# Gate and up columns of a half-filled chunk in one stationary operand: a shared SwiGLU network

**Profiler page.** How to read it: one execution, slowest core, us unless ns; L and a number is a source line. 1 busy time by engine, 2 the same in 40 slices (tenths; PEclk the granted TensorE clock), 3 DMA queues, 4 the chain that set the end, 5 groups by cost and what they waited for, 6 DMA issues and landing times. The chain is left out here.

```text
span 3537.2 us, 63832 instructions
## 1 busy us (share of the span) xinstructions
PE 3045.8 (86%) x18869; PEld 1684.4 (48%) x18948; DVE 2642.8 (75%) x4773; ACT 1560.0 (44%) x2096; POOL 968.5 (27%) x1132
## 2 busy tenths in 40 slices
PE   5884499999998989999899996675599999799998
PEld 3552133332332333333333323554488888677777
DVE  4885888887887878878788833877477777566666
ACT  1442066666665656666566673111244444211111
POOL 1775001111111111011110113777323232333332
PEclk8997599999999999999999997665799999899999
DMA  2775301111111121111211103553545454422222
GB/s 66 189 205 154 83 18 49 49 51 41 39 46 50 47 54 31 45 50 45 54 33 46 36 7 99 173 160 134 173 151 163 150 162 151 132 90 89 89 89 71
DMA packets 384983, 315.04 MB, mean 89 GB/s; under 512 B 111724, under 2 KB 371288, under 8 KB 384728
## 3 DMA queue, kind: packets, MB, share of 16 engines
q1 hardware_dynamic: 372440, 278.31, 27.2%
q0 software_dynamic: 12288, 33.57, 2.8%
HBM read 194.27 MB, written 116.92 MB: 88 GB/s over the span
## 5 line engine op out<-in xcount | busy, mean ns | idle before, releaser
L867 ACT ACTIVATE probs<-ps_s 128x1024 f32<-128x1024 f32 (+3 forms) x1280 | 1077.7, 895 | 734.7 <-PE ps_s L1015 733.9
L892 DVE TENSOR_REDUCE piece_rest<-ps_m 128x1 f32<-128x512 f32 (+3 forms) x1296 | 800.4, 665 | 128.9 <-PE ps_m L989 89.6
L892 DVE TENSOR_REDUCE piece_late<-ps_m 128x1 f32<-128x512 f32 (+3 forms) x944 | 594.6, 676 | 86.7 <-PE ps_m L989 45.2
L847 POOL TENSOR_SCALAR_AFFINE_SELECT probs<-probs 128x256 f32<-128x256 f32 x512 | 205.0, 406 | 1602.7 <-ACT probs L867 1597.6
L1015 PE MATMUL ps_s<-q_st,k_st 98*128 98x512 bf16 (+7 forms) x2560 | 604.6, 354 | 44.7 <-issue 24.8
L989 PE MATMUL ps_m<-k_st,q_st 48*128 48x512 bf16 (+5 forms) x3328 | 522.2, 322 | 126.3 <-DMA q_st<-qk_parts 47.5
L1031 PE MATMUL ps_o<-probs,vs 128*32 128x512 f32 (+3 forms) x5120 | 607.5, 547 | 14.1 <-POOL probs L847 6.1
L989 PEld LDWEIGHTS ps_m<-k_st,q_st 48*128 48x128 bf16 (+2 forms) x3328 | 199.4, 97 | 786.9 <-DVE piece_rest L892 340.7
L1015 PEld LDWEIGHTS ps_s<-q_st,k_st 98*128 98x128 bf16 (+1 forms) x2560 | 200.1, 99 | 331.1 <-issue 116.6
L1745 ACT ACTIVATE act_g<-ps_g 128x512 f32<-128x512 f32 x117 | 69.9, 597 | 279.7 <-PE ps_u L1837 279.7
L2029 ACT ACTIVATE act_g<-ps_g 128x512 f32<-128x512 f32 x96 | 57.1, 595 | 295.9 <-PE ps_u L2129 244.6
(11 more groups left out here) (228 smaller groups left out, 5057.2 us busy)
## 6 DMA issues: line engine op xcount, KB each, us to landing
qk_parts<-parts SPq DMA_DIRECT2D x128, 192.0 KB, 2.8
k_st<-qk_parts SPq DMA_DIRECT2D x768, 32.0 KB, 1.8
q_st<-qk_parts SPq DMA_DIRECT2D x768, 32.0 KB, 1.8
x_r<-expert_rows SPq DMA_DIRECT2D x39, 512.0 KB, 4.5
expert_made<-made SPq DMA_DIRECT2D x39, 512.0 KB, 2.9
x_in<-in_L_attn_x_dram SPq DMA_DIRECT2D x32, 512.0 KB, 4.7
v_ones<-v_out SPq DMA_DIRECT2D x64, 256.0 KB, 4.7
vs<-v_ones SPq DMA_DIRECT2D x64, 256.0 KB, 3.5
```

The source lines that it names most:

```text
L847: pool.affine_select(out=block_now, in_=block_now, compare_op=ALU.is_ge, fill=0.0, base=0, pattern=[[0, 2], [1, P]], channel_multiplier=-1 ...
L867: act.activation(probs[:, u % PSLOTS, 2 * pair:2 * pair + 2, j * P:ST], ps_s[:, pair, :, j * P:ST], ACT.Exp, scale=SCALE).then_inc(exp_don ...
L892: v.tensor_reduce(dst, ps_m[:, bank, 0:n * w].rearrange("p (n w) -> p n w", n=n), AX.X, ALU.max) \
```

**Starting point.**

- time, median of 3 runs: 3543.25 us (3541.63 to 3543.59)
- the profiled execution's own time: 3538.94 us
- its span in the profile: 3537.2 us
- mean granted TensorE clock: 0.921
- TensorE matmul busy, whole span: 3045.8 us (86%)
- stretch 3200 to 3300 us (shared stage): PE, DVE, ACT, POOL busy: 90.96, 67.63, 15.74, 41.48 us of 100, clock 0.98
- `up` matmuls of the shared stage (L2129): 6 groups of 192, 74.9 to 77.9 us busy each
- `down` matmuls (L2140): 3 groups of 384, 107.7 to 112.1 us busy each
- idle of PE before L2140, until DVE hid_low L2073: 36.2 us in 41 waits, longest 2.3 us

**Reference program.**

```python
def _swiglu_mlp(x, wg, wu, wd):
    return jax.nn.silu(x @ wg) * (x @ wu) @ wd
...
y = jnp.einsum('te,etd->td', combine, expert_out).astype(x.dtype)
y = y.reshape(identity.shape)
return y + _swiglu_mlp(identity, sw_gate, sw_up, sw_down)
...
x = x + gb * _L0_ffn_ref(h, gate_w, w_gate, w_up, w_down, sw_gate, sw_up, sw_down)
```

**Modification.** The sixth chunk's stationary operand (`wg`, chunk 5) holds 64 gate columns and, in place of zeros, the last 64 up columns. One pass of six matmuls gives the gate in partitions 0 to 63 of `ps_g` and the up projection in partitions 64 to 127. ScalarE reads the lower half and writes its silu to partitions 64 to 127; VectorE works on the upper 64 partitions; the 64 rows of `sw_down` lie in the upper partitions of `wd`'s last chunk and zeros in the lower ones. `wu` has five chunks instead of six. The padding of `wg` and `wu` by GpSimd is gone, the weight loads by SyncE are five instead of four and no longer wait for the padding.

```diff
--- before.py
+++ after.py
@@ -1877,6 +1877,8 @@
 
     NC = -(-FS // P)
     full = FS // P
+    HALF_CHUNK = FS - full * P
+    UPPER = slice(P - HALF_CHUNK, P)
     GS = 3
     PICKS = TOPK * TPS
     with ExitStack() as ctx:
@@ -1892,10 +1894,10 @@
         gb, weight, made_at = C["gb"], C["weight"], C["made_at"]
 
         wg = sb("sg_w", [P, DC, NC * P])
-        wu = sb("su_w", [P, DC, NC * P])
+        wu = sb("su_w", [P, DC, full * P])
         wd = sb("sd_w", [P, NC, D])
         wg_p = [sb(f"sg_{part}", [P, DC, NC * P], F32R) for part in PARTS]
-        wu_p = [sb(f"su_{part}", [P, DC, NC * P], F32R) for part in PARTS]
+        wu_p = [sb(f"su_{part}", [P, DC, full * P], F32R) for part in PARTS]
         wd_p = [sb(f"sd_{part}", [P, NC, D], F32R) for part in PARTS]
         h2_p = [sb(f"h2_{part}", [P, 2, DC, ST], F32R) for part in PARTS]
         h2 = sb("h2_5", [P, 2, DC, ST])
@@ -1940,17 +1942,17 @@
         summed = sem("p5_summed")
         gated_done = sem("p5_gated")
         stored = sem("p5_stored")
-        W_DMAS = 4
+        W_DMAS = 5
 
         block = ctx.enter_context(nc.Block())
 
         @block.sync
         def _(sp):
-            sp.wait_ge(padded, 3)
             sp.dma_start(wg[:, :, 0:FS], sw_gate.rearrange("(c p) f -> p c f", p=P)).then_inc(w_in, 16)
-            sp.dma_start(wu[:, :, 0:FS], sw_up.rearrange("(c p) f -> p c f", p=P)).then_inc(w_in, 16)
+            sp.dma_start(wg[:, :, FS:NC * P], sw_up.rearrange("(c p) f -> p c f", p=P)[:, :, full * P:FS]).then_inc(w_in, 16)
+            sp.dma_start(wu[:, :, :], sw_up.rearrange("(c p) f -> p c f", p=P)[:, :, 0:full * P]).then_inc(w_in, 16)
             sp.dma_start(wd[:, 0:full, :], sw_down[0:full * P, :].rearrange("(j p) n -> p j n", p=P)).then_inc(w_in, 16)
-            sp.dma_start(wd[0:FS - full * P, full, :], sw_down[full * P:FS, :]).then_inc(w_in, 16)
+            sp.dma_start(wd[UPPER, full, :], sw_down[full * P:FS, :]).then_inc(w_in, 16)
 
             def load(u, slot):
                 sp.wait_ge(h2_done, u + 1)
@@ -1978,11 +1980,8 @@
 
         @block.gpsimd
         def _(pool):
-            for w in (wg, wu):
-                pool.memset(w[:, :, FS:NC * P], 0.0).then_inc(padded, 1)
-            pool.wait_ge(padded, 2)
-            pool.memset(wd[FS - full * P:P, full, :], 0.0).then_inc(padded, 1)
-            pool.wait_ge(padded, 3)
+            pool.memset(wd[0:P - HALF_CHUNK, full, :], 0.0).then_inc(padded, 1)
+            pool.wait_ge(padded, 1)
             pool.sem_inc(out_done, 2)
 
             def gather(u, slot):
@@ -2026,12 +2025,16 @@
                     for i in range(NC):
                         act.wait_ge(gu_done, u * NC + (i + 1))
                         act.wait_ge(product, u * NC + (i + 1))
-                        act.activation(act_g[:, i % 2, :], ps_g[:, i % 2, :], ACT.Silu).then_inc(silu_done, 1)
+                        if i < full:
+                            act.activation(act_g[:, i % 2, :], ps_g[:, i % 2, :], ACT.Silu).then_inc(silu_done, 1)
+                        else:
+                            act.activation(act_g[UPPER, i % 2, :], ps_g[0:HALF_CHUNK, i % 2, :], ACT.Silu) \
+                                .then_inc(silu_done, 1)
                         if i == 2 and not (last and slot):
                             high_rows(u + 1, 1 - slot, it + (1 + slot))
 
             act.wait_ge(w_in, 16 * W_DMAS)
-            act.wait_ge(padded, 3)
+            act.wait_ge(padded, 1)
             for src, dst in ((wg, wg_p), (wu, wu_p), (wd, wd_p)):
                 act.activation(dst[0][:, :, :], src[:, :, :], ACT.Copy).then_inc(w_high, 1)
             high_rows(0, 0, 1)
@@ -2063,14 +2066,16 @@
 
             def hidden(u, i):
                 n = u * NC + i
+                part, up_now = (slice(0, P), ps_u) if i < full else (UPPER, ps_g)
                 v.wait_ge(silu_done, n + 1 + 2)
                 v.wait_ge(hid_done, n + 1)
-                v.tensor_tensor(hid_f[:, i % 2, :], act_g[:, i % 2, :], ps_u[:, i % 2, :], ALU.mult).then_inc(product, 1)
+                v.tensor_tensor(hid_f[part, i % 2, :], act_g[part, i % 2, :], up_now[part, i % 2, :], ALU.mult) \
+                    .then_inc(product, 1)
                 v.wait_ge(product, n + 1 + 2)
                 v.wait_ge(down_done, n + 1)
-                v.tensor_copy(hid[0][:, i % GS, :], hid_f[:, i % 2, :]).then_inc(hid_high, 1)
+                v.tensor_copy(hid[0][part, i % GS, :], hid_f[part, i % 2, :]).then_inc(hid_high, 1)
                 v.wait_ge(hid_high, n + 1)
-                v.tensor_tensor(hid[1][:, i % GS, :], hid_f[:, i % 2, :], hid[0][:, i % GS, :], ALU.subtract) \
+                v.tensor_tensor(hid[1][part, i % GS, :], hid_f[part, i % 2, :], hid[0][part, i % GS, :], ALU.subtract) \
                     .then_inc(hid_done, 1)
 
             def low_rows(u, slot):
@@ -2124,7 +2129,7 @@
             def up(u, i, slot):
                 pe.wait_ge(silu_done, u * NC + (i + 1))
                 pe.wait_ge(product, u * NC + (i + 1))
-                for w, dst in ((wg_p, ps_g), (wu_p, ps_u)):
+                for w, dst in ((wg_p, ps_g), (wu_p, ps_u))[0:2 if i < full else 1]:
                     for k, (c, (a, b)) in enumerate((c, parts) for c in range(DC) for parts in PRODUCTS):
                         last = pe.matmul(dst[:, i % 2, :], w[a][:, c, i * P:(i + 1) * P], h2_p[b][:, slot, c, :],
                                          start=(k == 0), stop=(k == DC * len(PRODUCTS) - 1))
```

**Effect.** Change in run time: -0.19%.

| | before | after |
|---|---|---|
| time, median of 14 runs each | 3543.0 us (3539.16 to 3545.16) | 3535.64 us (3533.03 to 3539.34) |
| ratio after to before | | 0.9981, 95% interval 0.9973 to 0.9989 |
| span of the profiled execution | 3537.2 us | 3531.6 us |
| mean granted TensorE clock | 0.921 | 0.921 |

The ratio stands for 6.7 us less (3.9 to 9.6 us); it is not the quotient of the two medians, which differ by 7.4 us. The forecast was 3539.5 us, 3.7 us less than the median known then.

The account below looks back on a forecast made before the run. Rounds bound by a chain of loads, splits, VectorE's hid_low and chunk 4's down product, not TensorE's chunk 5; 1.37 us each for first and last subtile, 0.74 less part of a DMA issue, 0.3: together 3.7, giving 3539.5 us, range 3534 to 3543.

Parts of the forecast that it names:

- In the looped subtiles the saving becomes a longer wait of about 1.56 us: Shared network's loop: TensorE, without six chunk 5 matmuls (1.37 us), waits about 1.56 us for hid_low before chunk 4's down product.
- 64 partitions instead of 128 shorten nothing on ScalarE and VectorE: Chunk 5's work on ScalarE and VectorE: still 512 columns a row, so half the partitions save no time.
- So the looped subtiles give nothing: Looped subtiles of the shared network: the round's chain goes through hid_low, not chunk 5, so removed matmuls save nothing there.
- First and last subtile run behind TensorE, 1.37 us each: First and last of sixteen subtiles: TensorE sets their time, so the removed matmuls save 1.37 us in each.
- The stage's start gains 1.0 us: loads issued 0.74 us earlier, a smaller su_low 0.3 us: Shared stage's start: weight loads skip the fills' wait, 0.74 us less part of a DMA issue; su_low shrinks, 0.3 us.
- The way to slower: the longer wait lets the clock fall in every round, some 26 us: Fifteen rounds: longer wait drops TensorE's clock, twelve matmuls slow in each, some 26 us added, 3566 us; slower given 0.04.

**Why the forecast got the direction right and its size too small.**

The change saves 6.7 us (3.9 to 9.6), not 21.9 us, because its six matmuls a subtile, 1.37 us, lie off the chain that sets a round of the loop. With the same six matmuls taken from chunk 0 in place of chunk 5, and nothing else changed, the kernel took 3521.98 us against 3543.67 us, by the ratio of the runs 21.3 us less; taken from chunk 5 alone, 3534.21 us, 8.9 us less. TensorE does the same work in both. What the change saves comes from the first subtile (0.9 us in the profiles), the last (1.39 us) and from rounds in which TensorE's clock falls; at the stage's start it loses 1.75 us.

Point by point:

- *In the looped subtiles the saving becomes a longer wait of about 1.56 us.* It does so in rounds with a full clock: TensorE's wait for hid_low ahead of the down product of chunk 4 went from 0.19 to 1.57 us, and these rounds take 27.5 to 28.6 us before and 27.6 to 28.6 us after.
- *64 partitions instead of 128 shorten nothing on ScalarE and VectorE.* Right: the product of silu and up projection takes 0.69 us on 64x512 and 0.68 us on 128x512, the silu 0.59 and 0.60 us.
- *So the looped subtiles give nothing.* This is the step that failed. It was read from one undisturbed round. In three of the fourteen rounds of the profile before, the granted clock stood at 0.50 for some microseconds, and just there TensorE worked through chunk 5: in one of them its passes took 2.56 and 1.56 us instead of 1.39 and 1.37. In all three the wait for hid_low vanished, and the round took 29.50 to 29.80 us. After, a round with such a fall takes 28.30 to 28.59 us. The slack of 1.57 us pays for the fall. The other profiles say the same: fifteen such rounds of three kernels with both passes in every chunk (the kernel before and two that change only its weight loads) take 29.33 to 30.29 us, mean 29.64; seven of two kernels with one pass in chunk 5 (the changed one, and the one that only leaves out this chunk's up pass) 28.09 to 28.60 us, mean 28.37. That is 1.27 us for each fall. With 3, 7 and 5 falls in the profiles of those three kernels it is an estimated 4 to 9 us a run, 3.8 us for three falls; the fourteen rounds of the two profiles, with three falls in each, differ by 2.61 us, as the eleven rounds without a fall took 1.05 us longer after. The Trainium skill, "TensorE: Matmul & The Clock Gate", Part 1, has the array at 1.2 GHz when cold and at 2.4 GHz when warm; the trace's levels of 0.50 and 1.00 agree.
- *First and last subtile run behind TensorE, 1.37 us each.* Right for the last (1.39 us). The first gave less: from the end of chunk 0's matmuls to the first add it took 27.95 us instead of 28.89, 0.94 us less, as with one pass in chunk 5 the down product of chunk 4 waits for VectorE there too. The two profiles differ by 1.69 us from the first split of h2 to the first add, but 0.75 us of that is the clock, which let chunk 0's matmuls take 5.16 us in one execution and 4.41 us in the other.
- *The stage's start gains 1.0 us: loads issued 0.74 us earlier, a smaller su_low 0.3 us.* Wrong in sign: from the stage's start to the first split of h2 it took 18.60 us instead of 16.85. su_low did shrink, from 1.75 to 1.48 us. The earlier issue alone was worth 0.1 to 0.35 us: with only the loads' wait for the fills taken out of the kernel before, the stretch took 16.50 us, against 16.60 to 16.85 us in three kernels that wait, and from the first issue to ScalarE's first split it took 9.98 us instead of 9.34 to 9.58. The load of 64 up columns alone, in pieces of 256 bytes, put into the kernel before, brought the stretch to 18.40 us. The Trainium skill, "DMA: Bandwidth & Descriptors", section Specifications, wants transfers of at least 512 bytes for full rate. The trace goes that way: these pieces took 18 ns each, 14 bytes per ns, those of 2560 bytes 117 ns, 22 bytes per ns. But 256 pieces of 18 ns are, by estimate, only 0.3 us over the 16 DMA engines, and the run also issues one load more, so that what made its 1.2 to 1.8 us is not shown. What else holds up the changed kernel's start (12.34 us from the first issue to the first split, 11.13 us with the narrow load alone) is open: the weight load issued last landed 10.51 us behind the first issue, and ScalarE began 1.83 us later without a wait that the trace shows.
- *The way to slower: the longer wait lets the clock fall in every round, some 26 us.* Not seen: three of fourteen rounds before and three after, and the fallen ones no longer cost anything that stands out. That the clock falls without the change, in rounds whose cost the change takes away, was missing from the forecast; the profile before showed it as a mean clock of 0.98 from 3200 to 3300 us.

So the forecast's sum of 3.7 us lacked a term of some 4 to 9 us for the rounds with a fallen clock, had 0.4 us too much for the first subtile, and had a gain of 1.0 us at the start that in truth was a loss of 1.75 us. These errors go opposite ways, so that the time came as near the forecast as it did is in part luck. The measured 6.7 us fits -0.9 - 1.4 - 3.8 to -6.3 + 1.75, that is 4.4 to 6.9 us less (an estimate: three falls, and five as the mean of the three kernels with both passes). In the two profiled executions, with three falls each, the stage differs by 4.0 us; that the other runs had more falls before is not shown, as they have no trace. Whether the change alters how often the clock falls is open: 3, 7 and 5 rounds with both passes against 3 and 4 with one are too few to tell.

**What to carry to other kernels.**

Ask which of an engine's instructions the chain of a round goes through, not how busy the engine is: here the same 1.37 us a round was worth 21.3 us in chunk 0 and 6.7 to 8.9 us in chunk 5. Read more than one round, and list all rounds with their granted clock: a chain read from an undisturbed round hides the rounds in which another engine sets the end, and slack on TensorE is worth something there. A load cut in two can cost more than the wait that it replaces: 1.2 to 1.8 us here, in one execution, against the 0.1 to 0.35 us that the dropped wait was worth.

**What the runs showed of the hardware.**

The clock fell to 0.50 after a wait of TensorE of only 1.8 to 2.95 us ahead of the down product of chunk 3, and only in every second round, where this wait is long (in the others it is 0.3 to 0.95 us, behind a wait of 1.7 us ahead of the down product of chunk 1, and 1.3 to 1.7 us in the last of the fourteen). Waits of that length did not always bring it: in the kernel before it fell after 2.03, 2.09 and 2.26 us, and not after 2.01 and 2.30 us. The number of such rounds in one execution was 3, 5 and 7 of fourteen with kernels that do the same work in the loop, which at 1.27 us each is a spread of some 5 us; the 14 runs of the kernel before spread over 6.0 us. That the falls make this spread is not shown, as one execution of each kernel has a trace.
